# Value matmuls of a key step in one block or in two halves

**Profile.** The page is one execution under the profiler, slowest core; times in us unless marked ns, Lnnn a source line. Parts: engine busy times, 40 slices in busy tenths (PEclk is TensorE's granted clock), DMA queues, the critical chain, the costliest instruction groups (busy, mean ns, idle before and its releaser), DMA issues. The chain is left out here.

```text
span 1680.1 us, 32797 instructions
## 1 busy us (share of the span) xinstructions
PE 1473.2 (88%) x9207; PEld 457.1 (27%) x9207; DVE 1306.9 (78%) x2850; ACT 1282.3 (76%) x1606; POOL 333.5 (20%) x445
## 2 busy tenths in 40 slices
PE   6787888888889899898889888988898899998888
PEld 3444212222222222222222222222222222222217
DVE  6897798888878788887788787878887888878606
ACT  3233238998888888887888788888888888888885
POOL 5565207300111001100110011001110011001505
PEclk9898659999999999999999999999999999999999
DMA  6333400311112112211221122112121122010206
GB/s 214 111 120 104 127 1 2 87 42 35 34 41 54 22 38 54 54 38 39 54 54 38 40 54 54 39 40 46 39 52 19 32 54 54 26 32 23 86 1 201
DMA packets 67616, 94.65 MB, mean 56 GB/s; under 512 B 17989, under 2 KB 52437, under 8 KB 67170
## 3 DMA queue, kind: packets, MB, share of 16 engines
q1 hardware_dynamic: 49408, 58.62, 13.2%
q0 software_dynamic: 10512, 29.44, 6.5%
q10 hardware_dynamic: 7506, 4.28, 0.9%
HBM read 67.74 MB, written 24.15 MB: 55 GB/s over the span
## 5 line engine op out<-in xcount | busy, mean ns | idle before, releaser
L1109 ACT ACTIVATE probs<-st_ps 128x1024 f32<-128x1024 f32 x1024 | 999.1, 1027 | 59.6 <-PE st_ps L1348 59.0
L1138 DVE TENSOR_REDUCE chunk_max<-wide_ps 128x1 f32<-128x512 f32 x1276 | 821.5, 685 | 176.7 <-PE wide_ps L1335 165.6
L1348 PE MATMUL st_ps<-q_st,k_st 51*128 51x512 f16 x2048 | 668.9, 388 | 1.4 <-ACT probs L1109 0.2
L1362 PE MATMUL o_ps<-probs,vh 128*32 128x512 f32 x4096 | 550.8, 610 | 0.7 <-ACT probs L1109 0.7
L1335 PE MATMUL wide_ps<-k_st,q_st 48*128 48x512 f16 x1276 | 425.0, 392 | 51.8 <-DVE chunk_max L1138 33.0
L1335 PE MATMUL wide_ps<-f_st,q_st 48*128 48x512 f16 x768 | 306.2, 400 | 97.7 <-ACT apart_abs L1078 72.4
L1078 ACT ACTIVATE apart_abs<-wide_ps 128x512 f32<-128x512 f32 x384 | 230.3, 600 | 184.9 <-PE wide_ps L1335 155.8
L1144 DVE CUSTOM_DVE_ANT_0 fold_sum<-wide_ps,apart_abs 128x512 bf16<-128x512 f32 x384 | 262.5, 684 | 28.4 <-PE wide_ps L1335 25.6
L1016 POOL COPY vh<-v_sb 128x256 f32 (+1 forms) x32 | 12.5, 396 | 983.4 <-ACT o_acc L1095 980.2
L1335 PEld LDWEIGHTS wide_ps<-k_st,q_st 48*128 48x128 f16 x1276 | 110.4, 94 | 324.8 <-DVE chunk_max L1138 153.9
L1335 PEld LDWEIGHTS wide_ps<-f_st,q_st 48*128 48x128 f16 x768 | 71.4, 93 | 455.6 <-DVE chunk_max L1138 205.7
(11 more groups left out here) (146 smaller groups left out, 931.1 us busy)
## 6 DMA issues: line engine op xcount, KB each, us to landing
q_st<-qk_parts SPq DMA_DIRECT2D x192, 64.0 KB
k_st<-qk_parts SPq DMA_DIRECT2D x192, 64.0 KB
qk_parts<-parts SPq DMA_DIRECT2D x16, 512.0 KB, 2.9
ffn_sorted<-y_tile SPq DMA_DIRECT2D x40, 128.0 KB, 3.9
xn<-xn_sb SPq DMA_DIRECT2D x8, 512.0 KB, 3.7
xc_sb<-in_L_attn_x_dram SPq DMA_DIRECT2D x32, 128.0 KB, 2.7
out_dram<-y_sb SPq DMA_DIRECT2D x32, 128.0 KB, 2.4
x_sb<-in_L_attn_x_dram ACTq DMA_DIRECT2D x6, 512.0 KB, 3.6
```

Of the source, the lines that this page charges most:

```text
L1109: nc.scalar.activation(probs[kt % P_BUFS][:, half * (L // 2):(half + 1) * (L // 2)], st_ps[half][:], ACT.Exp, scale=scale).then_inc(exp_do ...
L1138: nc.vector.tensor_reduce(maxima[:, qt, j:j + 1], wide_ps[k % WIDE][:], AX_X, ALU.max).then_inc(wide_read, 1)
L1348: mm = nc.tensor.matmul(st_ps[half][:, c * 512:(c + 1) * 512], k_st[u][HALF:HALF + RA, kt * P:(kt + 1) * P], q_st[u][HALF:HALF + RA, j * 5 ...
L1362: last = nc.tensor.matmul(o_ps[VW * c:VW * (c + 1), :], vh[u][:, kt, :], probs[kt % P_BUFS][:, c * 512:(c + 1) * 512], start=(kt == 0), st ...
```

**Old kernel.**

- median of 3 runs: 1681.56 us (1679.91 to 1681.67)
- profiled execution, its own time: 1681.86 us
- its span: 1680.1 us
- TensorE matmul busy: 1473.2 us (88%)
- VectorE busy: 1306.9 us (78%)
- ScalarE busy: 1282.3 us (76%)
- granted TensorE clock, mean: 0.965 of full speed

**Task.**

```python
xn = layernorm(x)                                  # x: 2 x 2048 x 256
w = einsum('bhqd,bhkd->bhqk', q, k * scale)        # 16 heads of 16
w = softmax(w, axis=-1)
o = einsum('bhqk,bhkd->bhqd', w, v)                # the change acts here
x = x + (o @ w_out + b_out) + ffn(xn)              # ffn: one of 8 experts for each token
```

**Change tried.** The value matmuls of step kt are issued in two halves of two column groups each. The first (chunks 0 and 1) goes ahead of the third pair of step kt + 1 and waits for the first exp of its step; the second (chunks 2 and 3) goes ahead of the first pair of step kt + 2 and waits for the second exp. The signal `pv_mm`, which frees the `probs` buffer, comes with the second half. No instruction is added to or taken from the value matmuls.

```diff
--- before.py
+++ after.py
@@ -1350,18 +1350,26 @@
                 if c:
                     mm.then_inc(st_mm, 1)
 
-            def values(slot, u, kt):
-
-                if kt == 0:
+            def values(slot, u, kt, half):
+
+                if kt == half == 0:
                     if not known(slot, 0):
 
                         pe.wait_ge(o_read, slot)
                     pe.wait_ge(vh_done, slot + 1)
-                pe.wait_ge(exp_done, slot * 2 * KT + 2 * kt + 2)
-                for c in range(QC):
+                pe.wait_ge(exp_done, slot * 2 * KT + 2 * kt + half + 1)
+                for c in range(2 * half, 2 * half + 2):
                     last = nc.tensor.matmul(o_ps[VW * c:VW * (c + 1), :], vh[u][:, kt, :], probs[kt % P_BUFS][:, c * 512:(c + 1) * 512],
                                             start=(kt == 0), stop=(kt == KT - 1), tile_position=(0, VW * c))
-                last.then_inc(pv_mm, 1)
+                if half:
+                    last.then_inc(pv_mm, 1)
+
+            def values_behind(slot, u, kt, half):
+
+                if kt >= 0:
+                    values(slot, u, kt, half)
+                elif not known(slot, 0):
+                    values(slot - 1, (u - 1) % HEAD_BUFS, KT + kt, half)
 
             def turn_shift(slot, k):
 
@@ -1405,16 +1413,16 @@
 
                         pe.wait_ge(stack_in[n], (i + (u + ahead) // HEAD_BUFS + 1) * 16 * LOADS)
                     for j in range(QC):
+                        if j == 0:
+                            values_behind(slot, u, kt - 2, 1)
+                        if j == 2:
+                            values_behind(slot, u, kt - 1, 0)
                         if searched(slot, kt):
 
                             bank_free(pe, slot, i, u, k)
                             search(k, n, qt, j, uses[k])
                             k += 1
                         scores(slot, u, kt, j)
-                    if kt:
-                        values(slot, u, kt - 1)
-                    elif not known(slot, 0):
-                        values(slot - 1, (u - 1) % HEAD_BUFS, KT - 1)
                     if kt == O_AT and not known(slot, 0):
                         bank_free(pe, slot, i, u, k)
                         turn_o(slot - 1, k)
@@ -1458,7 +1466,9 @@
                     turn_shift(0, k)
                     k += 1
             bodies(pe, slot_work)
-            values(SLOTS - 1, HEAD_BUFS - 1, KT - 1)
+            values(SLOTS - 1, HEAD_BUFS - 1, KT - 2, 1)
+            values(SLOTS - 1, HEAD_BUFS - 1, KT - 1, 0)
+            values(SLOTS - 1, HEAD_BUFS - 1, KT - 1, 1)
             pe.wait_ge(wide_read, base(SLOTS, BODIES, 0, BY_DVE))
             turn_o(SLOTS - 1, 0)
```

**Effect.**

| | before | after |
|---|---|---|
| median | 1681.62 us (1679.91 to 1682.58, 4 runs) | 1967.83 us (1964.98 to 1968.18, 4 runs) |
| span of the profiled execution | 1680.1 us | 1966.2 us |
| TensorE matmul busy | 1473.2 us (88%) | 1883.5 us (96%) |
| VectorE busy | 1306.9 us (78%) | 1347.5 us (69%) |
| ScalarE busy | 1282.3 us (76%) | 1331.1 us (68%) |

The time is 1.17 times that of before, interval [1.1679, 1.172]: 286 us slower.

A forecast was written before the change was run, and what follows sets the result against it. TensorE was to replace ScalarE as the limit, with steps of 3.00 us against 2.40. A head of 48.0 + 3.3 = 51.3 us is 8.5 more, 272 us by 32 heads, taken as 245: 1925 us, range 1840 to 1985.

The forecast's parts named there:

- ScalarE set the old step at 2.40 us, with slack on TensorE: Key step of a middle head: ScalarE's absolute value and two exps set 2.40 us; TensorE needs 2.01 us of it.
- A half costs nearly a whole block: Value matmuls: a half of two column groups still needs both rounds, estimated 0.93 to 1.00 us.
- Changing from pair to block has a price of its own: TensorE's key step: last pair to block takes 0.32 us, pair to pair 0.23; the split adds one more such change.
- Not waiting for the second exp ahead of the first half is worth nothing: Ahead of the value block: the removed wait is no cost here, as no idle time is shown there.
- The new step, set by TensorE: Key step after the change: 2 x (0.95 + 0.23 + 0.32) = 3.00 us on TensorE against 2.40, ScalarE idling.
- The size: Whole kernel: a head grows from 42.8 to 51.3 us, 8.5 more; by 32 heads 272 us, of which 245 taken.
- the one taken off at the end: Whole kernel: last heads with fewer searches and waits that slack swallows give a little back, 272 us becoming 245.
- the rest of its work: A head outside its sixteen steps: 4.4 us for transposes, feed-forward and waits, of which 3.3 kept as TensorE's own.
- The way to the other side: Value blocks: a half costs about 0.55 us, steps stay 2.40, about 1 us per head goes, 1650 us; faster 0.04.

**Why the prediction was right.**

The main cause: the four value matmuls of a key step run side by side in four column groups, and a block of them takes about 1 us of TensorE however few groups are in it. In two blocks they take 2 x 0.99 us of a step and not 1.00. With the second change from pair to block that makes a step of 3.04 us of TensorE work, where the old step of 2.39 to 2.40 us was set by ScalarE or VectorE. That the blocks' length is the cause is shown by one kernel above all: with the halves at the new places and with the new waits, but each half of four groups and 256 columns, a block took 0.57 us and the kernel 1636.8 us. With the halves of two groups put one right behind the other at the old place they ran as one block of 1.00 us again, and the kernel took 1682.1 us; with the four matmuls issued one by one at four places each took 0.98 us, and the kernel 3044.2 us in its one run.

The forecast was 1925 us with a range of 1840 to 1985; 1967.8 us were measured. Point by point:

- **ScalarE set the old step at 2.40 us, with slack on TensorE.** The slack was there: TensorE's own work adds up to 2.01 us. That ScalarE set every step was read off one window and is wrong in part. The step ahead of that window takes 2.39 us with ScalarE busy for 2.13; there VectorE was the one without a gap, with four reductions in 2.48 us. Nor was 2.40 a fixed limit: the kernel of 256 columns, which adds up to 2 x (0.57 + 0.23 + 0.31) = 2.22 us on TensorE, has steps of 2.22 us in which TensorE is busy throughout. The forecast did not suffer, as TensorE's new 3.04 us lies above all of these.
- **A half costs nearly a whole block.** Right: 0.93 to 1.00 us was estimated, 0.99 measured. One matmul alone took 0.98, so a group more adds about 0.01 us. The Trainium skill, "TensorE: Matmul & The Clock Gate", section "Part 3: Packing small matmuls — row/col tiling", says that packed matmuls span the duration of one plus about 4 ns for each further tile. As an estimate by that rule, four groups would take 12 ns more than one; the traces have 20 ns, read to 10 ns, and agree in kind.
- **Changing from pair to block has a price of its own.** A pair follows a pair after 0.23 us, and a block follows a pair after 0.30 to 0.32 us where nothing else waits, in every kernel. The Trainium skill, "TensorEngine Tiling (Array Packing)", section "Key Properties", says that a change of tiling mode drains TensorE; the 0.07 to 0.09 us fit, though no run here separates the drain from the rest. At one more change a step, 0.08 us in 512 steps is some 41 us, a small part of the whole.
- **Not waiting for the second exp ahead of the first half is worth nothing.** Right at the old place: with the halves behind each other there, each with its own wait, the time was 1682.1 us.
- **The new step, set by TensorE.** Right: 3.00 us was forecast, 3.04 measured: 0.95 for a half should have been 0.99, and 0.32 for the pair ahead of it 0.30.
- **The size.** The head's growth was forecast as 8.5 us and was 8.97 (43.59 to 52.56). By 32 heads that is 272 us forecast and 287 us measured. The term that went wrong is the one taken off at the end, 27 us, for the last heads with their fewer searches and for waits that slack would swallow. The last two heads went the other way: they grew by 12.1 us each and the 26 ahead of them by 8.8. Without searches the old step was shorter, 2.11 us in the last head, and the new one is still 2.97. The spans differ by 286.1 us, nearly the full 287. The rest of the miss, 15 us, is what is left of three errors in a head that partly cancel, by luck: 0.6 us too little for its sixteen steps, 0.6 too little for the rest of its work, and 0.8 too little for the head before, which was read from one window of 42.8 us and not from the mean.
- **The way to the other side**, that a half costs half a block: out for halves of two groups, 0.99 us. Nothing shared holds the groups up, as one alone takes 0.98. A half that is short for another reason, cut to 256 columns, took 0.57 us and the kernel 1636.8 us, where the forecast gave 1650 for blocks of 0.55 us.

What stays open: why the kernel of 256 columns is 45 us faster than before. Its own waits alone bring nothing at the old place, and with one whole block moved between the two halves of the scores the kernel took 1767.6 us, 86 more. So short blocks evenly among the pairs are the likely reason; this is argued from those two, from ScalarE's waits (6.7 to 5.3 us a head) and from the steps of 2.22 us, and no run separates place from length.

**What to carry to other kernels.**

Matmuls that share TensorE by column groups are one piece of work: before splitting them or moving one away, count blocks, not matmuls, and price each block by one of its members, which were all equally long here. If such a block has to be split in time, cut every member along its moving columns, so that each part still fills all groups. Before calling an engine the limit of a step, look at the steps next to it. And read the busy time of a group beside count times mean: when the first grows and the second does not, overlap has been lost.

**What the runs showed that was not expected.**

- A single value matmul (32 columns of weights, 512 moving, float32, two instructions of about 0.6 us) keeps TensorE for 0.98 us, and three more in the other groups add 0.02 us.
- Half the moving columns take the block from 1.00 to 0.57 us, not to 0.50: 0.43 us go with 256 of the columns, and by these two points 0.14 us would stay, at a granted clock of 1.00 in these steps.
- Moving a whole block by half a step, with the same work and no wait added to the code, cost 5.0%, part of it perhaps by the clock (0.97 for 0.99). With a block of 0.57 us at that place and another ahead of the first pair there was a gain of 2.6%.
- The head with the least work grew most: the last one, without searches, from 33.8 to 47.5 us.
